# First attention layer of a vision tower: row maxima issued ahead of the scores in each TensorE step

## The edit

In each step of TensorE's loop, `rows` is issued ahead of `score` and no longer behind it. The further pieces of a step then follow `score` instead of `rows`; the set of instructions, the tiles and the orders of the other engines stay.

```diff
@@ -1557,10 +1557,10 @@
                 tau = i + LEAD
                 for t in range(T):
                     u = i * T + t
+                    if u + AHEAD < N * T:
+                        rows(u + AHEAD)
                     if u + 1 < N * T:
                         score(u + 1)
-                    if u + AHEAD < N * T:
-                        rows(u + AHEAD)
                     if t == 0 and i % H == 6 and i // H + 1 < B:
                         need(pe, k_read, min(tau, NT))
```

## What the kernel has to compute

```python
# h: [8, 1024, 64], from bilinear sampling at learned points (8 points a token, softmax over the points)
def _L0_attn_ref(v, WQ, WK, WV, Wout, bout):       # v = layernorm(h), 8 heads of 64 channels each
    q = (v @ WQ).reshape(B, S, H, C)
    k = (v @ WK).reshape(B, S, H, C)
    val = (v @ WV).reshape(B, S, H, C)
    scores = jnp.einsum('bshc,bthc->bsth', q, k) * SCALE
    A = jax.nn.softmax(scores, axis=2)
    u = jnp.einsum('bsth,bthc->bshc', A, val).reshape(B, S, H * C)
    return u @ Wout + bout
...
h = h + _L0_attn_ref(_layernorm(h, axis=-1), ...)
```

## Where the time went without the edit

| | |
|---|---|
| time, median of 3 (lowest to highest) | 3168.61 us (3168.03 to 3175.16) |
| the profiled execution: its own time, its span | 3180.88 us, 3179.2 us |
| TensorE busy over the span | 2592.2 us (82%) |
| VectorE busy over the span | 2216.4 us (70%) |
| ScalarE busy over the span | 1380.3 us (43%) |
| granted TensorE clock, mean | 0.896 |

### Its profile

How to read it: one execution, slowest core, us unless ns; L and a number is a source line. 1 busy time by engine, 2 the same in 40 slices (tenths; PEclk the granted TensorE clock), 3 DMA queues, 4 the chain that set the end, 5 groups by cost and what they waited for, 6 DMA issues and landing times. The chain is left out here.

```text
span 3179.2 us, 37802 instructions
## 1 busy us (share of the span) xinstructions
PE 2592.2 (82%) x13622; PEld 991.2 (31%) x13622; DVE 2216.4 (70%) x3283; ACT 1380.3 (43%) x2211; POOL 650.4 (20%) x720
## 2 busy tenths in 40 slices
PE   3234999999999999999999376894358999479997
PEld 3221333333333333333332332221332333322322
DVE  6586888888888888888654445565546664456665
ACT  3112555555555555555554343453234445323332
POOL 1275333333333433320000200001002221100000
PEclk9755999999999999999999588897569999589998
DMA  3132111111111111110000000000000000000001
GB/s 107 36 104 81 51 44 47 47 44 52 41 54 41 52 43 48 47 41 1 1 1 1 1 5 1 1 1 1 3 0 1 1 2 1 1 16 1 1 1 27
DMA packets 50448, 83.25 MB, mean 26 GB/s; under 512 B 23217, under 2 KB 33457, under 8 KB 50273
## 3 DMA queue, kind: packets, MB, share of 16 engines
q0 software_dynamic: 24576, 67.14, 7.2%
q1 hardware_dynamic: 25696, 13.83, 1.6%
HBM read 78.11 MB, written 2.10 MB: 25 GB/s over the span
## 5 line engine op out<-in xcount | busy, mean ns | idle before, releaser
L1667 ACT ACTIVATE l0a_ex<-l0a_p_s 128x512 f32<-128x512 f32 x1024 | 555.8, 595 | 647.2 <-PE l0a_p_s L1531 643.7
L1828 DVE TENSOR_REDUCE l0a_down<-l0a_p_m 128x1 f32<-128x1024 f32 x512 | 625.8, 1222 | 232.9 <-PE l0a_p_m L1514 232.8
L1454 POOL DMA_INDIRECT tkd_patch<-pixels,tk_I_all x512 | 511.0, 998 | 769.3 <-DVE tkd_half L1738 627.5
L1531 PE MATMUL l0a_p_s<-l0a_q_full,l0a_K_two 64*128 64x512 f32 x2048 | 580.9, 644 | 16.2 <-ACT l0a_ex L1667 16.2
L1543 PE MATMUL l0a_p_z<-l0a_ex,l0a_V_two 128*64 128x512 f32 x2048 | 558.5, 623 | 17.0 <-DVE l0a_z L1840 16.8
L1531 PEld LDWEIGHTS l0a_p_s<-l0a_q_full,l0a_K_two 64*128 64x128 f32 x2048 | 155.6, 186 | 437.6 <-ACT l0a_ex L1667 310.4
L1031 DVE TENSOR_REDUCE q1a_part<-q1a_p_r 128x4 f32<-128x512 f32 x288 | 180.1, 685 | 86.5 <-PE q1a_p_r L890 56.5
L994 ACT ACTIVATE q1a_ex<-q1a_p_s 128x1024 f32<-128x1024 f32 (+1 forms) x192 | 145.6, 809 | 181.1 <-PE q1a_p_s L937 180.9
L1514 PE MATMUL l0a_p_m<-l0a_K_bf,l0a_q_bf 64*128 64x512 bf16 x1024 | 199.3, 383 | 22.5 <-DVE l0a_down L1828 22.5
L2192 PE MATMUL m1e_p_a<-m_X_all,m1e_w_in 64*128 64x512 f32 x352 | 199.1, 646 | 17.8 <-DVE m1e_spread L2275 16.8
L2265 ACT ACTIVATE m1e_act_h<-m1e_p_a 128x512 f32<-128x512 f32 x176 | 105.1, 597 | 238.0 <-PE m1e_p_b L2192 238.0
(11 more groups left out here) (428 smaller groups left out, 3562.2 us busy)
## 6 DMA issues: line engine op xcount, KB each, us to landing
tks_patch<-patches SPq DMA_DIRECT2D x8, 1024.0 KB, 5.4
tkd_patch<-pixels,tk_I_all POOLq DMA_INDIRECT x512
l0a_q_full<-l0a_shift SPq DMA_DIRECT2D x128, 4.0 KB
out_tokens<-g_hid SPq DMA_DIRECT2D x1, 2048.0 KB, 11.1
m1e_w_in<-w SPq DMA_DIRECT2D x2, 340.0 KB
q_Q_all<-q1a_shift SPq DMA_DIRECT2D x32, 4.0 KB
m1e_w<-w SPq DMA_DIRECT2D x1, 320.0 KB
l1a_q_full<-l1a_shift SPq DMA_DIRECT2D x16, 4.0 KB
```

What stands on the lines that cost most here:

```text
L1454: nc.gpsimd.indirect_dma_start(out=patch[r][:, n, :], out_offset=None, in_=d["pixels"], in_offset=bass.IndirectOffsetOnAxis(ap=I_all[:, ta ...
L1531: mm = nc.tensor.matmul(p_s[(2 * u + r) % 3][:], K_two[half_of(r), b % 2, t * P:(t + 1) * P], q_full[i % 3][half_of(r), r * HS:(r + 1) * H ...
L1667: nc.scalar.activation(ex[:, c % RE], p_s[c % 3][:], ACT.Exp).then_inc(exp_done, 1)
L1828: reduce(down[i % 2][:, t:t + 1], p_m[:], AX.X, ALU.max, negate=True).then_inc(m_taken, 1)
```

## Timing with the edit

The kernel now needs 2.3% less time.

| | before | after |
|---|---|---|
| time, median of 4 | 3171.28 us | 3102.03 us (3101.93 to 3108.73) |
| ratio, 95% interval | | 0.9772 (0.9751 to 0.9793) |
| first to last pair of values in the interleaved stage, by their starts in the trace | 1434.4 us | 1365.5 us |

The kernel became faster by 69 us by the medians, and the interleaved stage alone became 68.9 us shorter in the trace. The two traces differ by 79 us in all; the other 10 us lie outside the stage, where the edit changes nothing, and where the part behind the stage took between 1423 and 1433 us in the five traces of this case. The stage is shorter, so a stretch of the same length now holds more of it: more matmuls and more work of VectorE, ScalarE and TensorE; VectorE rises from 1011 to 1064 us busy.

What follows compares the result with a forecast made beforehand. The prediction took TensorE to bound the stage, with VectorE close behind. Its terms, -16.8 - 8 + 12 - 3, summed to about -16 us, giving a forecast of 3153 us, between 3126 and 3178.

Steps and rivals of the forecast that it cites:

- the waits of TensorE: In the stage: removing no work, the change can win only these, about 30 us, and whatever each matmul's new neighbours cost.
- The order of weight loads: In TensorE's matmul order: counted as a gain of 3 us, with a range of 25 us either way.
- The values' wait for the copied totals: Behind an iteration's last step: the totals' copy starts earlier, covered by rows plus score; nearly all of 16.8 us won.
- The scores' waits for exponentials: In seven iterations normalising the next image: VectorE's sums, ahead of ScalarE, start earlier; 8 of 16.2 us won.
- A late copy of the query: Before the shift: exponentials start about 0.31 us later, the copy ends some 0.2 us late; 12 us lost over 62 iterations.
- The rows' wait for maxima: In 11 places, 22.5 us: taken to lie mostly in the start and left as it is.
- TensorE's busy share of 97%: In the stage: TensorE busy 1119.36 of 1150 us at a granted clock of 0.99, taken as the bound.

## Review

### Why the prediction was wrong

The prediction said 16 us faster, from the waits of TensorE; the kernel became 69 us faster, with a ratio of 0.9772 (0.9751 to 0.9793). The direction was right. The main cause of the outcome is the term that it set at 3 us: the f32 weight loads of the scores, exposed in the old order and hidden in the new one, were worth 48.5 us.

1. *The order of weight loads, counted as a gain of 3 us with 25 us either way.* This is the step that failed; no row stood behind the 3 us. It measured 48.5 us over the stage, 0.095 to 0.098 us in each of 498 steps. In the old order the f32 scores came right behind the values, whose matmuls use another tiling of the array (128x64 against 64x128 tiles); their weight loads began only when the scores began, and of the two passes in which the trace shows the scores' matmuls the second followed the first after 0.53 us. In the new order the bf16 rows come there, the f32 loads run while the rows stream, and the passes stand 0.43 us apart. The cause is shown by runs that put an extra bf16 pair of the rows' size ahead of the scores. In the old order (with VectorE's copy of the totals moved first) the distance from scores to rows shrank from 0.96 to 0.86 us, and the pair cost 57 us where its own 0.22 us in 512 steps would be 113 us; in the new order, where nothing was left to hide, the same pair cost 94 us, and the plain step was 2.41 us in both. These runs show that the cost lies in the f32 scores standing first behind the values. That it is the load itself is read from the starts of the loads; the pair was not tried in f32.
2. *The values' wait for the copied totals, 16.8 us, nearly all won.* Right: 20.0 us, 16.8 of waits and some 3 more behind them. It was no main cause: with VectorE's copy moved ahead of its product and the order of TensorE kept, this wait went, and the kernel took 3163.48 us, a ratio of 0.9965 or only 11 us less than the kernel before in its executions of that time (median 3178.15 us), part of it given back at the turning of the keys (5.7 us) and in the scores' waits.
3. *The scores' waits for exponentials, 8 of 16.2 us won, since VectorE's sums start earlier.* Right only for the scores: their waits fell from 16.2 to 10.1 us, but in the same six iterations the rows now wait about 3.8 us more for maxima (item 5). What the prediction did not have is the clock: behind each of six such waits the granted clock fell to 1.2 GHz before the change, and behind two after it, which is worth about 6 us of the 68.9.
4. *A late copy of the query, 0.2 us in each of 62 iterations, 12 us lost.* It came, at half the size: 0.11 us in most of 63 shifts, 5.5 us. The prediction's own rows leave less than it took: the copy ended 0.24 us ahead of the shift, and 0.31 us later is 0.07 us too late. ScalarE's copy now ends at about 1017.5 us, and the shift follows the scores after 1.06 us instead of 0.95.

ScalarE (its copy of the query) and TensorE in the new order, around the fourth step of an iteration:

```profile
1016.52 1.01 ACT L1661 COPY l0a_q_full<-l0a_p_q 128x1024 f32<-128x1024 f32 x1
```

```profile
1016.52 1.02 PE L1531 MATMUL l0a_p_s<-l0a_q_full,l0a_K_two 64*128 64x512 f32 x4
1017.58 0.39 PE L1521 MATMUL l0a_p_q<-g_ident,l0a_down 128*8 128x128 f32 x2
```

5. *The rows' wait for maxima left as it was.* A small miss: 5.0 us more in the loop, 3.8 of it the waits of item 3 and the rest at the lower clock. With the step made 0.22 us longer again by the extra pair, the 5.0 us were gone: VectorE has less room when TensorE's step is short.

The terms other than the weight loads came to about -18 us, against -13 forecast. That they lie so near is in part luck: the late copy was priced at twice its size, the exponentials and maxima together won little, and the clock gave back what no term had.

The trace before held what was needed. In it a pass of the scores took 0.53 us from start to start and the next one 0.43, and the loads of the scores began no earlier than the scores; the loads of the rows began 0.43 us ahead of the rows (1023.81 against 1024.24). The prediction took TensorE's busy share of 97% as full use, but those 0.10 us per step were counted as busy.

The Trainium skill bears on this in two places. "TensorEngine Tiling (Array Packing)", section Key Properties, says that changing the tiling mode drains the engine: the traces agree, in the new order a piece of the same tiling follows the scores after 0.858 us and one of another tiling after 0.952. "TensorE: Matmul & The Clock Gate" gives a load as columns divided by 1.2 in ns (section LDWEIGHTS), by which 128 columns are an estimated 107 ns, and says that the fast weight load brings nothing for fp32 (section Weight-path perf modes): the f32 scores' exposed load of 0.105 us agrees. Behind the same change of tiling the bf16 rows lost about 0.01 us (0.226 us to the scores, where an undisturbed pair takes 0.216); why so little, no run here shows.

### What to carry to other kernels

A TensorE that reads 97% busy can still lose a tenth of a microsecond in each step: compare the starts of the passes of one matmul and see whether its weight loads begin ahead of it. Where the tiling of the array changes, try the piece with the cheapest weight load first (here a bf16 pair that was there anyway; an extra one cost more than it hid), and the f32 pieces of the same tiling behind it, so that their loads run under its stream. Price an order of matmuls by start-to-start distances for every pair of neighbours in the trace, times the number of steps.

### What had not been expected of the hardware

In these kernels the first of scores, rows and values behind a change of tiling paid 0.105 us where its weights are f32 with 128 columns, and about 0.01 us where they are bf16; the f32 values with 64 columns paid 0.05 us (their passes stand 0.48 us apart, 1022.27 and 1022.75 in the kernel before, against 0.43). In the new order the f32 loads of the scores' first pass, for both row halves, began with the bf16 matmuls on the same rows of the array, at 1008.87 us, and ran under them. A further bf16 pair between two pieces of the same tiling cost 0.216 us, with no sign of its load. Behind a wait of 2.4 us the granted clock fell to 1.2 GHz in all six places of the kernel before, so such a wait cost TensorE 1.5 us more than its length; in the old order with the extra pair it fell behind two of six waits of nearly the same length (2.35 us late from start to start), so a price for the next wait cannot be had from these runs.
